# Values' bias added at the split of the outputs, weight loads and splits spread over queues and engines, and an FFN quantisation shared by three engines with x transposed by DMA

**Profiler page.** One profiled execution on the slowest core, in us unless ns is written; L12 is line 12 of the kernel. 1 busy time (PEld: TensorE's weight loads), 2 busy tenths in 40 slices (PEclk: granted clock), 3 DMA queues, 4 the chain that ended last, 5 costly groups with the idle time before them and its releaser, 6 DMA issues.

```text
span 313.7 us, 7989 instructions
## 1 busy us (share of the span) xinstructions
PE 267.0 (85%) x3010; PEld 193.6 (62%) x3014; DVE 238.9 (76%) x477; ACT 198.3 (63%) x539; POOL 214.1 (68%) x267
## 2 busy tenths in 40 slices
PE   5888987389679999889999999999999589896642
PEld 4656655358548878668788778887786243343431
DVE  3768779537937788498788799788858638996996
ACT  3578888427526777286786667788722359985900
POOL 3569999938938996677779788986762416560352
PEclk9999999959959999999999999999999769999998
DMA  7936946956913599337568747458780000000123
GB/s 244 359 112 135 153 101 143 218 109 144 208 33 69 70 137 169 69 74 100 101 99 115 151 80 97 69 88 123 115 170 0 0 0 3 0 0 1 42 94 134
DMA packets 93236, 32.38 MB, mean 103 GB/s; under 512 B 82357, under 2 KB 92942, under 8 KB 93198
## 3 DMA queue, kind: packets, MB, share of 16 engines
q1 hardware_dynamic: 93084, 31.86, 52.3%
q10 hardware_dynamic: 50, 0.01, 0.0%
q0 software_dynamic: 64, 0.00, 0.0%
HBM read 9.45 MB, written 2.10 MB: 37 GB/s over the span
## 4 chain that ended last, share of the span: by engine, by line
PE 43%; POOL 21%; DVE 17%; DMA 6%; issue 5%; ACT 5%; SPq 1%; POOLq 0%; DVEq 0%; ACTq 0%
PE bank L1104 24%; POOL prob L522 8%; POOL prob L519 5%; PE bank L1160 4%; PE pv L1104 4%; DVE hq L1042 4%; DMA xT<-x 3%; PE bank L1337 3%; PE bank L1209 3%; DVE y L1084 2%; DVE peaks L1061 2%; ACT prob L654 2%; DMA probT<-prob 1%; PE bank L1151 1%; PE pv L1127 1%
## 5 line engine op out<-in xcount | busy, mean ns | idle before, releaser
L522 POOL TENSOR_TENSOR prob<-prob 128x480 f16<-128x480 f32 x64 | 70.6, 1104 | 5.3
L654 ACT ACTIVATE prob<-bank,exp_bias 128x120 f32<-128x120 f32 x256 | 71.5, 362 | 2.1
L519 POOL TENSOR_SCALAR prob<-prob 128x480 f16<-128x480 f32 x64 | 39.3, 614 | 32.8 <-ACT prob L654 32.3
L851 DVE TENSOR_REDUCE bank<-bank 128x4 f32<-128x480 f32 x64 | 39.2, 658 | 20.9 <-PE bank L1160 20.7
L1104 PE MATMUL bank<-xT,Wq_hi 128*128 128x512 f16 x128 | 40.1, 397 | 7.5 <-DMA xT<-x 6.6
L1104 PE MATMUL bank<-Wo_hi,oT_hi 128*128 128x256 f16 x128 | 35.4, 276 | 1.0 <-DVE x_sb L894 0.9
L1104 PE MATMUL bank<-Wo_lo,oT_hi 128*128 128x256 f16 x128 | 35.3, 276 | 0.0
L1104 PE MATMUL bank<-Wo_hi,oT_lo 128*128 128x256 f16 x128 | 35.2, 275 | 0.0
L1104 PEld LDWEIGHTS pv<-v_hi,probT 120*128 120x128 f16 x512 | 27.4, 99 | 4.5 <-DMA probT<-prob 0.7
L669 ACT ACTIVATE k_hi<-bank,bk_sb 128x240 f16<-128x240 f32 x32 | 14.9, 465 | 24.2 <-PE bank L1104 24.2
L1104 PE MATMUL pv<-v_hi,probT 120*128 120x65 f16 x512 | 29.7, 195 | 0.5 <-DMA probT<-prob 0.3
(11 more groups left out here) (173 smaller groups left out, 742.8 us busy)
## 6 DMA issues: line engine op xcount, KB each, us to landing
x_sb<-in_x SPq DMA_DIRECT2D x4, 512.0 KB, 3.7
out<-y SPq DMA_DIRECT2D x8, 256.0 KB, 2.1
Wk_stage<-in_L_xattn_Wk SPq DMA_DIRECT2D x4, 256.0 KB, 5.9
Wv_stage<-in_L_xattn_Wv SPq DMA_DIRECT2D x4, 256.0 KB, 6.0
Wq_stage<-in_L_xattn_Wq SPq DMA_DIRECT2D x4, 256.0 KB, 6.2
Wo_f<-in_L_xattn_Wo SPq DMA_DIRECT2D x1, 1024.0 KB, 8.8
probT<-prob SPq DMA_TRANSPOSE x64, 3.2
ctx_sb<-in_ctx SPq DMA_DIRECT2D x4, 240.0 KB, 3.7
```

Source lines behind the costliest of these rows:

```text
L519: nc.gpsimd.tensor_scalar(prob16[:, ring, hd, 0, :, 0:SK], prob[:, ring, hd], 1.0, 0.0, ALU.mult, ALU.add).then_inc(split_hi[hd], 1)
L522: nc.gpsimd.tensor_tensor(prob16[:, ring, hd, 1, :, 0:SK], prob[:, ring, hd], prob16[:, ring, hd, 0, :, 0:SK], ALU.subtract).then_inc(spli ...
L654: last = nc.scalar.activation(prob[:, ring, hd, u], S_bank[hd][:, u * SK:(u + 1) * SK], ACT.Exp, bias=exp_bias[:, ring, hd, u:u + 1], scal ...
L851: nc.vector.tensor_reduce(S_bank[hd][:, 4 * SK:4 * SK + 4], S_bank[hd][:, 0:4 * SK].rearrange("p (u k) -> p u k", u=4), X, ALU.max).then_i ...
```

**Old kernel.**

| | before |
|---|---|
| median of 3 runs | 313.65 us (311.76 to 316.69) |
| profiled execution, own time | 315.54 us |
| its span in the profile | 313.7 us |
| TensorE busy | 267.0 us (85%) |
| VectorE busy | 238.9 us (76%) |
| GpSimd busy | 214.1 us (68%) |
| ScalarE busy | 198.3 us (63%) |
| chain that ended last | PE 43%, POOL 21%, DVE 17%, DMA 6%, issue 5%, ACT 5% |
| mean granted TensorE clock | 0.959 of full |

**Computes.**

```python
def xattn(q, k, v, ...):                       # b=8, n_q=256, n_k=120, dm=256, H*D=1024
    qh, kh, vh = q @ Wq + bq, k @ Wk + bk, v @ Wv + bv      # per head
    scores = where(causal, -inf, qh @ kh.T)
    att = softmax(scores / sqrt(D))
    return (att @ vh) @ Wo + bo
def act_fake_quant(x, clip):                   # one scale for the whole tensor
    scale = sigmoid(clip) * max(abs(x)) / 127
    return clip(round(x / scale), -128, 127) * scale
def ffn(x, ...):                               # I = 704; weights quantised by row
    xq = act_fake_quant(x, clip_x)
    gate, up = xq @ wq(w_gate).T, xq @ wq(w_up).T
    h = act_fake_quant(silu(gate) * up, clip_down)
    return h @ wq(w_down).T
x = x + xattn(layernorm(x), ctx, ctx, ...)
x = x + ffn(layernorm(x), ...)
```

**Modification.**

- Attention, values' bias: bv is added where the transposed outputs are split, as ScalarE's bias operand and in VectorE's low part. GpSimd's sums of bv times Wo, TensorE's spreading of them and the step that copied it are gone; bo is loaded to all partitions by a DMA with a broadcast source. The additions of bo to x move to earlier steps.
- Weights: ScalarE splits Wk and Wv straight from the loaded chunk, GpSimd scales and splits off the low part for Wk alone, VectorE for Wv. The FFN's weights load in six pieces in steps 5 to 13 (three loads in steps 4 to 7 before); their maxima and rounding move by a step or more.
- FFN, x: chunks 1 to 3 of the quantised x are transposed by DMAs instead of TensorE with ScalarE's copies; the filler matmuls around the first scale go from 22 and 9 to 14 and 4, and TensorE waits for the peaks of the first four reductions before it begins them.
- FFN, gate and up: tiles 11 and 19 move from VectorE to GpSimd; the pair peaks are taken at the odd tiles.
- FFN, h: of the eight half chunks, two are rounded by ScalarE and clipped by VectorE in two passes as before; the other six are rounded by GpSimd, shifted and clipped below by ScalarE's Relu, and clipped above and shifted back by VectorE in one pass from bf16 to bf16. The residual sums of outputs 4 to 6 stay on GpSimd, the other five are VectorE's (before: six on GpSimd, two on VectorE).

The diff, cut to its core:

```diff
-POOL_SUMS = 2 * CH - 2
+BY_SCALAR = 2
+POOL_SUMS = range(4, 2 * CH - 1)
+POOL_ROWS = (11, 19)
 SIL_RING = 4
-WARM = (8, 12, 22, 9, 14, 12)
+WARM = (8, 12, 14, 4, 14, 12)
...
-        WS_STEPS = {-2: 2, 0: 3}
         WQ_STEPS = {-2: 1, 0: 2, 2: 3}
         WO_STEPS = {3: 0, 6: 1}
-        BO_STEP, CLIP_STEP = 8, 8
+        CLIP_STEP = 8
         STATS_STEPS = {0: 1, 5: 2, 8: 3}
         LN1_STEPS = {8 * p + 1 + i: (p + 1, i) for p in range(PAIRS - 1) for i in range(2)}
         LN2_STEPS = {15: (0, 0), 16: (0, 1), 23: (1, 0), 24: (1, 1), 30: (2, 0), 31: (2, 1)}
         RSTD2_STEPS = {8 * p + 14: p for p in range(PAIRS - 1)}
         PEAK_STEPS = {23: 0, 26: 1}
-        XB_STEPS = {9: (0, 0), 10: (0, 1), 13: (1, 0), 14: (1, 1), 20: (2, 0), 21: (2, 1), 22: (3, 0), 25: (3, 1)}
-        PAD_STEP, WSCALE_STEP = 12, 23
-        WMAX_STEPS = {14: (0, 0, 3), 15: (0, 3, 6), 16: (1, 0, 3), 17: (1, 3, 6), 22: (2, 0, 2)}
-        ROUND_STEPS = {24: (0, 0, 3), 25: (0, 3, 6), 26: (1, 0, 3), 27: (1, 3, 6), 28: (2, 0, 1), 29: (2, 1, 2)}
+        XB_STEPS = {5: (0, 0), 7: (0, 1), 8: (1, 0), 13: (1, 1), 18: (2, 0), 20: (2, 1), 21: (3, 0), 25: (3, 1)}
+        PAD_STEP, WSCALE_STEP = 12, 22
+        WMAX_STEPS = {14: (0, 0, 3), 15: (0, 3, 6), 16: (1, 0, 3), 17: (1, 3, 6), 19: (2, 0, 2)}
+        ROUND_STEPS = {23: (0, 0, 3), 24: (0, 3, 6), 25: (1, 0, 3), 26: (1, 3, 6), 27: (2, 0, 1), 28: (2, 1, 2)}
+        LOAD_STEPS = {5: (0, 0), 6: (0, 1), 7: (1, 0), 9: (1, 1), 10: (2, 0), 13: (2, 1)}
...
-            return n % 2 == 0
+            return n % 2 == 0 or n in POOL_ROWS
 
         def n_pool(n):
 
-            return n // 2 + 1
+            return sum(on_pool(i) for i in range(n + 1))
...
-                if g in (4, 6):
-                    dst, w = ((wg_f, w_gate), (wu_f, w_up))[g // 2 - 2]
-                    full = (IT - 1) * P
-                    sp.dma_start(dst[:, 0:IT - 1, :], w[0:full, :].rearrange("(t p) n -> p t n", p=P)).then_inc(ffn_w_in, 16)
-                    sp.dma_start(dst[0:ILAST, IT - 1, :], w[full:I, :]).then_inc(ffn_w_in, 16)
-                if g == 7:
-                    sp.dma_start(wd_f[:, :, 0:I], w_down.rearrange("(t p) n -> p t n", p=P)).then_inc(ffn_w_in, 16)
+                if g in LOAD_STEPS:
+                    which, half = LOAD_STEPS[g]
+                    if which == 2:
+                        sp.dma_start(wd_f[:, half, 0:I], w_down[half * P:(half + 1) * P, :]).then_inc(wd_in, 16)
+                    else:
+                        dst, w = ((wg_f, w_gate), (wu_f, w_up))[which]
+                        t0, t1 = ((0, 3), (3, IT - 1))[half]
+                        sp.dma_start(dst[:, t0:t1, :], w[t0 * P:t1 * P, :].rearrange("(t p) n -> p t n", p=P)).then_inc(ffn_w_in, 16)
+                        if half:
+                            sp.dma_start(dst[0:ILAST, IT - 1, :], w[(IT - 1) * P:I, :]).then_inc(ffn_w_in, 16)
...
+            for c in range(1, CH):
+                sp.wait_ge(xq_done, c + 2)
+                sp.dma_start_transpose(xqT[:, c * TP:(c + 1) * TP, :, :].rearrange("p t k c -> p (t k) c"),
+                                       x_part(xq, c + 1).rearrange("p t d -> p (t d)")).then_inc(xqT_in[c], 16)
             for t in range(NT // 2):
-                if t < POOL_SUMS:
-                    sp.wait_ge(res_done, t + 1)
+                if t in POOL_SUMS:
+                    sp.wait_ge(res_pool, t - POOL_SUMS[0] + 1)
                 else:
-                    sp.wait_ge(res_late, t - POOL_SUMS + 1)
+                    sp.wait_ge(res_done, t + 1 - len([i for i in POOL_SUMS if i < t]))
                 sp.dma_start(out_v[:, 2 * t:2 * t + 2, :], y[:, 2 * t:2 * t + 2, :]).then_inc(stored, 16)
...
                 if pair == 0:
-                    pool.wait_ge(bo_done, 1)
-                    pool.wait_ge(out_added, 2 * i + 2)
-                elif i == 0:
+                    pool.wait_ge(bo_in, 16)
+                    pool.wait_ge(ln_done, 1)
+                else:
                     pool.wait_ge(ln_pool, 2 * pair)
                 xs = x_sb[:, pair * TP + 2 * i:pair * TP + 2 * i + 2, :]
                 nc.gpsimd.tensor_tensor(xs, xs, bo_all[:, :].unsqueeze(1).broadcast_to((P, 2, DM)),
...
-            def weights_scaled(c):
+            def wk_low(c):
+
                 cols = slice(c * WC, (c + 1) * WC)
-                pool.wait_ge(w_in[c], 48)
-                for n in ("Wk", "Wv"):
-                    nc.gpsimd.tensor_scalar(Wstage[n][:, :, cols], Wstage[n][:, :, cols], WSCALE, 0.0,
-                                            ALU.mult, ALU.add).then_inc(w_scaled, 1)
-
-            def value_bias(quarter):
-
-                for i in range(2):
-                    slot = 2 * quarter + i
-                    last = nc.gpsimd.tensor_scalar(bv_wo[:, min(quarter, 1), i, :], Wo_f[:, slot, :], bv_sb[:, slot:slot + 1], 0.0,
-                                                   ALU.mult, ALU.add)
-                last.then_inc(bv_times, 1)
-
-            def value_bias_sum(quarter):
-
-                pool.wait_ge(bv_times, quarter + 1)
-                if quarter > 1:
-                    pool.wait_ge(bo_chain, quarter - 1)
-                nc.gpsimd.tensor_tensor(bv_wo[:, 0], bv_wo[:, 0], bv_wo[:, 1], ALU.add).then_inc(bo_chain, 1)
-
-            def weights_low(c):
-                cols = slice(c * WC, (c + 1) * WC)
-                for i, n in enumerate(("Wk", "Wv")):
-                    pool.wait_ge(w_hi, 3 * c + i + 1)
-                    nc.gpsimd.tensor_tensor(W16[n][1][:, :, cols], Wstage[n][:, :, cols], W16[n][0][:, :, cols],
-                                            ALU.subtract).then_inc(wkv_lo, 1)
+                pool.wait_ge(w_hi, 3 * c + 1)
+                pool.wait_ge(wk_lo, c)
+                nc.gpsimd.tensor_scalar(Wstage["Wk"][:, :, cols], Wstage["Wk"][:, :, cols], WSCALE, 0.0,
+                                        ALU.mult, ALU.add).then_inc(wk_scaled, 1)
+                pool.wait_ge(wk_scaled, c)
+                nc.gpsimd.tensor_tensor(W16["Wk"][1][:, :, cols], Wstage["Wk"][:, :, cols], W16["Wk"][0][:, :, cols],
+                                        ALU.subtract).then_inc(wk_lo, 1)
 
             first_rstd(0)
             pool.dma_start(clips[:, 0:1], clip_x.rearrange("(a n) -> a n", a=1)).then_inc(clip_in, 16)
             pool.dma_start(clips[:, 1:2], clip_down.rearrange("(a n) -> a n", a=1)).then_inc(clip_in, 16)
-            weights_scaled(1)
...
-                    weights_low(W_STEPS[g])
-                if g in WS_STEPS:
-                    weights_scaled(WS_STEPS[g])
-                if g == 5:
-                    pool.wait_ge(bias_scaled, 1)
-                    pool.wait_ge(wo_in, 16)
-                    value_bias(0)
-                    value_bias(1)
-                if g in (6, 7):
-                    value_bias_sum(g - 5)
-                    pool.wait_ge(bo_chain, g - 5)
-                    value_bias(g - 4)
-                if g == BO_STEP:
-                    value_bias_sum(3)
-                    pool.wait_ge(bo_chain, 3)
-                    nc.gpsimd.tensor_tensor(bv_wo[:, 0, 0, :], bv_wo[:, 0, 0, :], bv_wo[:, 0, 1, :], ALU.add).then_inc(bo_chain, 1)
-                    pool.wait_ge(bo_chain, 4)
-                    pool.wait_ge(bo_in, 16)
-                    nc.gpsimd.tensor_tensor(bv_wo[0:1, 0, 0, :], bv_wo[0:1, 0, 0, :], bo_row[:, :], ALU.add).then_inc(bo_summed, 1)
+                    wk_low(W_STEPS[g])
...
+            pool.wait_ge(xq_done, 2)
...
+            pool.wait_ge(scale_done, 2)
+            for g in range(BY_SCALAR, 2 * CH):
+                nc.gpsimd.tensor_scalar(half_chunk(h, g), half_chunk(h, g), scales[:, 3:4], ROUND,
+                                        ALU.mult, ALU.add).then_inc(hp_done, 1)
+            for n in POOL_SUMS:
                 pool.wait_ge(y_done, n + 1)
                 ys = y[:, 2 * n:2 * n + 2, :]
-                nc.gpsimd.tensor_tensor(ys, ys, x_sb[:, 2 * n:2 * n + 2, :], ALU.add).then_inc(res_done, 1)
+                nc.gpsimd.tensor_tensor(ys, ys, x_sb[:, 2 * n:2 * n + 2, :], ALU.add).then_inc(res_pool, 1)
...
-            act.dma_start(bo_row[:, :], bo.rearrange("(a n) -> a n", a=1)).then_inc(bo_in, 16)
+            act.dma_start(bo_all[:, :], bo.rearrange("(a n) -> a n", a=1).broadcast_to((P, DM))).then_inc(bo_in, 16)
...
-                        act.wait_ge(w_scaled, 2 * c + i - 1)
+                        act.wait_ge(w_in[c], 48)
                     nc.scalar.activation(W16[n][0][:, :, cols], Wstage[n][:, :, cols], ACT.Copy,
-                                         scale=1.0 if c else WSCALE).then_inc(w_hi, 1)
+                                         scale=WSCALE).then_inc(w_hi, 1)
...
-                nc.scalar.activation(oT[0][:, n % SLOTS, :], turned_view(n)[:, :], ACT.Copy).then_inc(ot_hi, 1)
+                nc.scalar.activation(oT[0][:, n % SLOTS, :], turned_view(n)[:, :], ACT.Identity,
```

(111 more changed lines are left out.)

19 lines of the change are left out of this document (7 added, 12 removed).

**Estimate beforehand.** GpSimd was taken to pace attention from 20 to 90 us and VectorE the end from 285 us; gains 5.5 + 2 + 0.5 + 5.5 + 1.5 = 15, less 2, so 13: 300.5 us, 293 to 308 with 8 chances in 10.

**After the run.** The edit saved 5.3% of the run time.

| | before | after |
|---|---|---|
| median | 314.46 us (4 runs, 311.76 to 316.69) | 296.59 us (4 runs, 295.79 to 299.08) |
| ratio | | 0.947, 95% interval 0.937 to 0.957 |
| span of the profiled execution | 313.7 us | 297.2 us |
| its own time | 315.54 us | 299.08 us |

The kernel is faster by 5.3%. The profiled execution of after was the longest of its four, and TensorE's mean granted clock was the lowest in it (0.969 against 0.971, 0.975 and 0.985 in the others).

A forecast was written before the change was run, and what follows sets the result against it.

The forecast's parts named there:

- GpSimd paces attention up to 90 us, at 7.24 us a step: Attention, 20 to 90 us: ten steps of 7.24 us in GpSimd's chain of waits, against 6.1 where TensorE is the bound.
- Values' bias: Attention: GpSimd's bias groups and closing sums cost about 10 us, some 6 on the chain; removing them gains 5.5 us.
- Weights' scaling and low parts: Attention: Wv's low part and three scalings leave GpSimd, about 5 us; with ScalarE and TensorE almost fully busy, gain 2.
- TensorE's wait for the transposed x: Attention, second pair: the 6.6 us wait may shrink with the FFN's loads put behind the transpose; gain 0.5 us.
- waits that surface elsewhere: Whole kernel: 2 us taken off the 15 us sum of gains, leaving 13.
- The last stage: End, from 285 us: GpSimd rounds six half chunks, VectorE's work falls from 24 to 18 us; gain 5.5 us.
- The first two half chunks: Last stage: VectorE keeps about 3 us for these two.
- The five sums: Last stage: VectorE's residual sums, priced at 5 x 0.84 us.
- The single pass: Last stage: VectorE's pass over the other six half chunks, priced at 6 x 0.8 us.
- Gate and up: FFN: ScalarE loses three copies, VectorE two tiles, TensorE five filler matmuls, GpSimd gains two tiles; 1.5 us, partly lost if clock drops.
- The fear that less filler would make TensorE colder: Gate and up: a clock drop would lose part of the 1.5 us; colder TensorE might stall the stage.
- The strongest way to the other side: VectorE and GpSimd block each other through the last stage, DMA transposes or colder TensorE stall gate and up: 321 us.

**Why the prediction was right on the total and wrong on several of its terms.**

The prediction gave 300.5 us, 293 to 308, and faster by over 2%; the kernel took 296.59 us against 314.46, 5.3% less. Its range and direction held, but part of that is luck: two terms were too large by 1.3 and 2.2 us, two too small by 1.5 and 3.4, one of 2.3 us was missing, and 2 us were taken off for new waits that did not come, so the misses made up for each other in part.

**The main cause.** Attention runs in 32 slots, and VectorE's division of each slot's weighted values marks where it is. Most of the gain is attention: 12.5 of the 16.5 us between the two profiled spans were gained before x was rounded. There two waits went away and one shrank, each shown by a run. GpSimd's sums of values' bias times Wo held TensorE up once, 4.1 us in one wait, and TensorE's granted clock was 0.76 from 83 to 97 us, where it was 1.00 without the sums; with that part alone changed in the kernel before, the kernel took 307.72 us instead of 313.67 and attention 7.0 us less. TensorE waited 6 us for the DMA transpose of the second pair's x, which stood behind 704 KB of FFN weights, and 3.4 us once they were issued after it; with the loads put back early in the changed kernel attention took 3.9 us more. And VectorE waited 4.2 us for GpSimd's addition of bo to the second pair; with those additions and the wait for both put back attention took 2.3 us more. 7.0 + 3.9 + 2.3 = 13.2 us, of the 13.5 us by which attention shrank from slot 0's division to slot 31's (204.4 to 190.9). The first slots gave 0.7 more, which makes 13.9; half a microsecond is what runs of the same attention scatter by. Slot 0's division came 0.8 us later (31.02 against 30.19 us), and the stretch from attention's end to x's rounding took 0.15 us more, which leaves the 12.5; the start of slot 0 scattered from 30.64 to 31.92 us in the runs that followed, the kernel before with the bias alone changed among them (31.44).

**GpSimd paces attention up to 90 us, at 7.24 us a step: a mean over unlike steps.** From slot 0 to slot 8 most divisions followed each other after 5.3 to 6.9 us, and two gaps were 14.2 and 13.2 us long. The two are 15.2 us above 6.1 us a step, which is nearly all that these steps lose (15.5 us). One is TensorE's wait for the DMA transpose, the other its wait for GpSimd's sums; the mean hides the first of them.

**Values' bias, 5.5 us predicted: right, a little small.** The prediction took the part of GpSimd's sums that lay on the chain, and it was the largest single part. In the two traces the gap at slot 8 fell by 5.8 us; changed alone, it was worth 7.0 us. The prediction saw the lower clock behind the wait and gave it no price.

**Weights' scaling and low parts, 2 us predicted: too large.** It argued that ScalarE and TensorE, almost fully busy in those 30 us, would cap a gain of 5 us on GpSimd. The gain was less than that: from slot 0 to slot 3 16.8 us passed instead of 17.5, so 0.7 us, and that in every run that kept this part of the change. Even this did not bring slot 3 forward (47.71 us before, 47.86 after), since slot 0 came later.

**TensorE's wait for the transposed x, 0.5 us predicted: this term was the most mis-sized.** It was 3.9 us. The profile of the kernel before gave the waits, 6.6 us in all and 6.0 of them at once, and the diff put the loads behind the transpose. The wait fell from 6.0 to 3.4 us, and TensorE's granted clock in the 12 us after it rose from 0.76 to 0.88. The prediction counted neither the queueing nor the clock, although it had read a lower clock after the other long wait.

The Trainium skill, in TensorE: Matmul & The Clock Gate, section "Part 1: The HAM clock gate", says that the clock has two states, 1.2 and 2.4 GHz, and goes to the lower after idleness. The trace agrees in kind: in two runs the granted clock was 0.50, the lower level, in the 8 us after x's scale was awaited, and in the 8 us before that TensorE had been busy for 4.7 and 4.1 us. A value such as 0.76 is a stretch's mean of the two levels.

**The second pair's bias additions: missed.** The sum had no term for them; its 2 us for "waits that surface elsewhere" went the wrong way, since a known wait went away instead. The sign was in the trace of the kernel before: one step of 9.46 us among steps of 6.1, with VectorE waiting 4.2 us for GpSimd's addition. The additions' new steps stood in the diff, and the narrower wait too.

**The last stage, 5.5 us predicted, 3.3 measured.** The mechanism was right: VectorE sets the time there, before and after. In the changed kernel's last 24.3 us it waited 1.6 us for ScalarE's first rounding and 0.4 us for TensorE, and the chain holds nothing of GpSimd. VectorE's busy time fell from 23.3 to 19.2 us, and with the old last stage put back the stage took 27.6 us instead of 24.3. The size was off because two terms were priced without what GpSimd's work does to VectorE. The first two half chunks were to cost about 3 us and took 5.3: their second pass took 1.71 us beside GpSimd's rounding, where the same shape took 0.55 in the other six. The five sums were priced at 0.84 us and took 1.16 on average, 1.17 to 1.20 beside GpSimd's rounding, 0.69 alone, and 1.57 for the last, beside GpSimd's own sums. The single pass went the other way, 0.55 us against 0.8 priced. GpSimd's six passes took 13.4 us, a little over the 13 allowed for, but nothing on the chain waited for them. Without VectorE's five sums, 5.8 us of work, the stage took 21.9 us, only 2.4 less: three of the single passes then took 1.16 to 1.25 us, GpSimd's six passes 12.3, and GpSimd's sums ended last. So the two engines do slow each other, and taking one contender away moves the contention on.

The Trainium skill, in SBUF — State Buffer, section "Who interferes with whom", says that a VectorE instruction with two inputs in SBUF contends with a GpSimd instruction that reads SBUF, and that copies and tensor_scalar in the two-port modes do as well, the later of the two being blocked. The trace agrees that they contend: VectorE's sum took 0.69 us alone and 1.17 to 1.20 beside GpSimd's rounding, and its bf16 pass 1.71 us in two cases beside it. In three other cases that pass took 0.55 us while GpSimd was rounding, and GpSimd's own passes then took about 2.3 us where its shortest took 1.55. So either engine can be the one that is held up; what decides it, no run here shows.

**Gate and up, 1.5 us predicted.** At the half clock the stretch took 38.1 us before and 37.4 after, 0.7 us; at a clock of 0.79 in its first 8 us 35.7 and 34.2, the latter with the old filler. So 0.7 to 1.5 us are the code's, and the 4.1 us between runs of the same code are the clock's. The fear that less filler would make TensorE colder did not come true: with the filler as before, 31 matmuls instead of 18, the kernel took 296.27 us, which cannot be told from 296.59, and in three of five runs with the shorter filler the clock was full in the first 8 us.

**The strongest way to the other side, mutual blocking of VectorE and GpSimd through the last stage**, is real in kind. As an estimate from the durations above, it cost VectorE 2.3 us in two second passes, 1.5 in three sums and 0.9 in the last sum, 4.7 us in all. But the kernel before paid as much: five of VectorE's clipping passes took 2.03 us beside GpSimd's sums instead of 0.96, 5.3 us. The contention moved to other instructions and did not grow. The transposes of x by DMA and the shorter filler did not stall gate and up either, which took 33.3 to 37.4 us against 38.1.

**What to carry to other kernels.**

Mark one instruction that every pipeline step has, and list its starts: a step of 13.2 or 9.5 us among steps of 6.1 names the place that a small change can win, and the engine's waits in that window name its cause. Price a wait of TensorE twice, once for itself and once for the granted clock behind it. And when work moves to GpSimd beside VectorE, take both at their slowed durations, and count what they already cost each other in the kernel before: here VectorE stayed the bound, so its own slowed passes set the stage and not GpSimd's.

**What the hardware showed that was not expected.**

- TensorE's half clock at the FFN's start moved by several us between runs of the same code: in the first 8 us of gate and up it was 0.50 in one, 0.59 in one and 1.00 in three, and cost up to 4.1 us. Thirteen more filler matmuls around the scale made no difference to the kernel's time that could be measured (296.27 against 296.59 us).
- A transpose by DMA queued behind 704 KB of plain loads landed in 5.7 us, and in 4.4 with those loads issued after it; the two loads' issues also put off its own by 1.2 us.
- GpSimd's fp32 multiply and add over 128x1536 took 1.55 us at its shortest and 2.63 at its longest in one stage. With VectorE's five sums left out the median fell from 2.34 to 2.04 us and the longest stayed 2.63.
- VectorE's clipping pass from fp32 to bf16 over 128x1536 took 0.96 us alone and 2.03 beside GpSimd's sums, and its second pass, bf16 to bf16, 0.55 us in most cases and 1.71 in two beside GpSimd's rounding.
